# A graph network's edge kernel: two stages, edge tails and sums by source, joined into one pipeline

**Profiler page.** The page is one execution under the profiler, slowest core; times in us unless marked ns, Lnnn a source line. Parts: engine busy times, 40 slices in busy tenths (PEclk is TensorE's granted clock), DMA queues, the critical chain, the costliest instruction groups (busy, mean ns, idle before and its releaser), DMA issues. The chain is left out here.

```text
span 3701.4 us, 51227 instructions
## 1 busy us (share of the span) xinstructions
PE 2176.4 (59%) x12923; PEld 1607.5 (43%) x12923; DVE 2457.1 (66%) x5026; ACT 876.0 (24%) x2257; POOL 2081.9 (56%) x1847
## 2 busy tenths in 40 slices
PE   2667777824854349888840788677544440113874
PEld 1224555513544336666630678555444440112553
DVE  7997888847857629999953898599643333443321
ACT  0003444401100025555520344333111110000000
POOL 4866777766700017777720556211377776773776
PEclk9999999955975569999975899889655555555887
DMA  1002222311445521111111000122233333433221
GB/s 26 17 13 55 56 56 71 79 28 33 126 111 180 160 50 31 31 31 31 30 40 1 35 0 1 49 77 77 57 49 44 43 38 70 112 111 86 93 91 55
DMA packets 161633, 216.83 MB, mean 59 GB/s; under 512 B 88245, under 2 KB 103289, under 8 KB 161314
## 3 DMA queue, kind: packets, MB, share of 16 engines
q1 hardware_dynamic: 83342, 168.39, 15.0%
q0 software_dynamic: 68544, 33.77, 7.5%
q10 hardware_dynamic: 9684, 13.97, 1.0%
HBM read 164.63 MB, written 57.42 MB: 60 GB/s over the span
## 5 line engine op out<-in xcount | busy, mean ns | idle before, releaser
L1613 POOL DMA_INDIRECT XS<-T,riI x200 | 230.1, 1150 | 324.4 <-issue 317.3
L2218 POOL DMA_INDIRECT TT<-l2a_R,idY x200 | 329.0, 1645 | 131.4 <-ACT l2a_R L2205 57.9
L1945 POOL TENSOR_TENSOR l1e_Gd<-XS,LG 128x320 f32 (+1 forms) x200 | 171.2, 877 | 273.7 <-POOLq L1937 165.7
L480 POOL DMA_INDIRECT XS<-in_x_dram,srcG x200 | 271.4, 1357 | 65.9 <-issue 65.9
L480 POOL DMA_INDIRECT RO<-RT,srcG x200 | 220.8, 1104 | 104.7 <-issue 64.9
L480 POOL DMA_INDIRECT XD<-in_x_dram,dstG x200 | 221.5, 1108 | 91.3 <-issue 63.2
L2263 POOL DMA_INDIRECT XS<-TT,gI x200 | 226.1, 1131 | 72.5 <-issue 61.8
L2436 POOL DMA_INDIRECT out_dram<-l3c_R,dstS x200 | 207.4, 1037 | 88.2 <-issue 62.1
L2185 PE MATMUL l2a_pS<-l2a_R,l2a_S 128*128 128x64 f32 x400 | 136.1, 444 | 151.0 <-ACT l2a_R L2205 151.0
L1629 POOL TENSOR_TENSOR l1c_Y<-l1c_Y,attB 128x320 f32<-128x320 f32 x200 | 163.2, 816 | 94.6 <-ACT l1c_Y L1672 93.1
L908 PE MATMUL l3a_en_ps<-M,l3a_en_sfl 128*2 (+1 forms) x400 | 46.6, 309 | 287.7 <-DVEq L2285 287.7
(11 more groups left out here) (449 smaller groups left out, 6321.8 us busy)
## 6 DMA issues: line engine op xcount, KB each, us to landing
l0e_S<-srcP SPq DMA_DIRECT2D x25, 576.0 KB
l0c_s_S<-dstP SPq DMA_DIRECT2D x25, 512.0 KB
l0e_s_S<-dstP SPq DMA_DIRECT2D x25, 512.0 KB
l1c_S<-dstP SPq DMA_DIRECT2D x50, 256.0 KB
l1g_S<-dstP SPq DMA_DIRECT2D x25, 512.0 KB, 3.3
l2a_S<-srcP SPq DMA_DIRECT2D x25, 512.0 KB
l3c_s_S<-dstP SPq DMA_DIRECT2D x25, 512.0 KB
M<-in_x_dram SPq DMA_DIRECT2D x25, 448.0 KB
```

The costliest lines, as they stand in the source:

```text
L480: pool.indirect_dma_start(out=to[:, t_, :], out_offset=None, in_=table, in_offset=bass.IndirectOffsetOnAxis(ap=index[:, t_:t_ + 1], axis=0 ...
L1613: pool.indirect_dma_start(out=XS[:, t_, :], out_offset=None, in_=T1, in_offset=bass.IndirectOffsetOnAxis(ap=riI[:, t_:t_ + 1], axis=0), bo ...
L1945: last = eng.tensor_tensor(Gd[:, hf % 2, j, :, :], XS[:, bass.ds(t_, 1), :].broadcast_to([P, H, D]), LG[:, 1, bass.ds(t_, 1), :].rearrange ...
L2218: pool.indirect_dma_start(out=TT, out_offset=bass.IndirectOffsetOnAxis(ap=idY[:, t_:t_ + 1], axis=0), in_=R[:, c % 2, j, :], in_offset=Non ...
```

**Starting point.**

| | us |
|---|---|
| median of 3 runs | 3689.09 |
| the profiled execution | 3703.07 |
| its span | 3701.4 |
| DVE busy | 2457.1 (66%) |
| PE busy | 2176.4 (59%) |
| POOL busy | 2081.9 (56%) |
| ACT busy | 876.0 (24%) |
| indirect adds of `scatter_sums` (POOL), 200 | 329.0, 1.645 each |
| whole span: bytes moved | 216.83 MB |

**Task.**

```python
h = relu(layernorm(x)); x = x + L0(h)            # per-destination standard deviation
h = relu(layernorm(x))
conv = gatv2(h, edges)                           # attention, 5 heads
y = layernorm(h + conv) * ln_g + ln_b
x = x + layernorm(y + (y @ fc_w + fc_b) @ fc1_w + fc1_b) * ln1_g + ln1_b
h = relu(layernorm(x)); x = x + segment_sum(edge_weight * h[dst], src)
h = relu(layernorm(x))
x = x + relu(norm_dst * segment_sum((h * norm_src)[src], dst) @ W3 + b3)
```

**Modification.** One function, `tails_and_sums`, has turns of four stages; the fourth is the sum by source of the chunk three turns older. In a turn VectorE first finishes the messages and the masks of that chunk, then does the tail's work, then the mean and the variance of the next chunk's messages. TensorE and ScalarE do two tiles of the sum between each two steps of the tail (hooks `between`), the last two after the tail. GpSimd issues the indirect adds in the same loop as its additions. The weight multiplication goes to the small scale vector instead of the message rows. The edge rows of TT start as zeros and take only the sums; the new `edge_totals` loads them in 5 parts, adds them to XD and stores the totals. `last_layer` takes its residual rows from XD. The filler matmul of the tail between its transposes and the second product is left out, and the other fillers write to the bank `pn`. The sums have 2 PSUM banks instead of 4.

```diff
-                        zeros = M[:, :, :].rearrange("p t d -> p (t d)")[:, 0:2 * D]
-                        sp.dma_start(TT[N + NT * P:N + ER].rearrange("(p k) d -> p (k d)", k=2), zeros).then_inc(s_y, 16)
+                        zeros = M[:, :, :].rearrange("p t d -> p (t d)")[:, 0:ER // P * D]
+                        sp.dma_start(TT[N:N + ER].rearrange("(p k) d -> p (k d)", p=P), zeros).then_inc(s_y, 16)
...
                 tr(q["ph"], q["h"]).then_inc(q["h_transposed"], 1)
+            between(0)
             keep(pe, q["blank"], of_n)
             if two:
...
-            q.update(blank=keep_setup(st, name), keep=fill)
+            q.update(blank=q[blank] if blank else keep_setup(st, name), keep=fill)
...
-        def tails():
+        def tails_and_sums():
...
-                q = tail_setup(st, "l1g_t", lambda k, shape: room(shape), (3, 1, 1))
+                q = tail_setup(st, "l1g_t", lambda k, shape: room(shape), (3, 0, 1), blank="pn")
...
+                nxc = room([P, G, D]); nsq = room([P, G, D])
+                m = room([P, 2, G, D]); R = room([P, 2, G, D])
+                S1 = room([P, 2, G, P])
+                S2 = room([P, 2, G, P])
+                pS = ps_in(st, "l2a_pS", [P, 2, 512])
...
+                        turn(eng, 0, 0, True, False, False, False)
+                        turn(eng, 0, 1, True, True, False, False)
+                        turn(eng, 1, 0, True, True, True, False)
+                        turn(eng, 1, 1, True, True, True, True)
+                        with eng.Fori(2, NCH // 2) as i:
+                            turn(eng, i, 0, True, True, True, True)
+                            turn(eng, i, 1, True, True, True, True)
+                        turn(eng, NCH // 2, 0, True, True, True, True)
+                        turn(eng, NCH // 2, 1, False, True, True, True)
+                        turn(eng, NCH // 2 + 1, 0, False, False, True, True)
+                        turn(eng, NCH // 2 + 1, 1, False, False, False, True)
...
+                        def src_rows(eng, v, u):
+                            eng.wait_ge(s_sf, v + 1)
+                            eng.dma_start(S2[:, u].rearrange("p g j -> p (g j)"),
+                                          srcP[bass.ds(v * G * P, G * P)].rearrange("(a n) -> a n", a=1)
+                                          .broadcast_to([P, G * P])).then_inc(s_sr[u], 16)
...
+                        def message_var(eng, v):
+                            xin = XD[:, bass.ds(v * G, G), :]
+                            centred.chunk(v, 4)
+                            centred(eng.tensor_reduce(nms[:, 0, :], xin, AX.X, ALU.add))
+                            centred(eng.tensor_scalar(nms[:, 1, :], nms[:, 0, :], -1.0 / D, None, ALU.mult))
+                            centred(eng.tensor_tensor(nxc, xin, bc(nms[:, 1, :], 2, [P, G, D]), ALU.add))
+                            centred(eng.tensor_tensor(nsq, nxc, nxc, ALU.mult))
+                            eng.tensor_reduce(nms[:, 2, :], nsq, AX.X, ALU.add).then_inc(s_v, 1)
+                        def message(eng, v, u):
+                            t_ = bass.ds(v * G, G)
+                            scaled.chunk(v, 3)
+                            eng.wait_ge(s_sd, v + 1)
+                            scaled(eng.reciprocal(nms[:, 0, :], nms[:, 3, :]))
+                            scaled(eng.tensor_tensor(nms[:, 0, :], nms[:, 0, :], ewF[:, t_], ALU.mult))
+                            scaled(eng.scalar_tensor_tensor(m[:, u], nxc, 0.0, bc(nms[:, 0, :], 2, [P, G, D]),
+                                                            ALU.max, ALU.mult))
+                            eng.wait_ge(s_sr[u], (v - u) * 8 + 16)
+                            eng.tensor_tensor(S1[:, u], S2[:, u], bc(carF[:, t_], 2, [P, G, P]), ALU.is_equal)\
+                                .then_inc(s_m, 1)
+                            eng.wait_ge(s_m, v * 2 + 2)
+                            eng.tensor_tensor(S2[:, u], S2[:, u], bc(srcF[:, t_], 2, [P, G, P]), ALU.is_equal)\
+                                .then_inc(s_m, 1)
+                        def turn(eng, i, u, one, two, three, four):
                             w = i * 2 + u
-                            step.turn(w, TAIL_STEPS - 1, flags[2] and (flags[0] or flags[1]))
-                            tail_dve(eng, step, q, w, u, flags,
-                                     XD[:, bass.ds(w * G, G), :] if flags[0] else None,
-                                     XD[:, bass.ds(w * G - 2 * G, G), :] if flags[2] else None)
-                            if flags[2]:
-                                eng.sem_inc(s_x, 1)
-                            if flags[0] and not last_turn(i, u):
+                            if four:
+                                message(eng, w - 3, 1 - u)
+                            step.turn(w, TAIL_STEPS - 1, three and (one or two))
+                            tail_dve(eng, step, q, w, u, (one, two, three),
+                                     XD[:, bass.ds(w * G, G), :] if one else None,
+                                     XD[:, bass.ds(w * G - 2 * G, G), :] if three else None)
+                            if one and not last_turn(i, u):
                                 sums_dve(eng, *next_chunk(i, u), s)
+                            if three:
+                                message_var(eng, w - 2)
+                        dve.memset(R[:, 1, G - 1, :], 0.0).then_inc(s_m, 1)
...
+                        for w in range(NCH + 3):
+                            v = w - 3
+                            for j in range(G):
+                                if j == G // 2 and w < NCH:
+                                    pool.wait_ge(q["xb_used"], w + 1)
+                                    pool.tensor_tensor(q["XB"][:, w % 2], XD[:, w * G:(w + 1) * G, :],
+                                                       bc(cD[:, 0, :], 1, [P, G, D]), ALU.add).then_inc(q["xb_ready"], 1)
+                                if v < 0:
+                                    continue
+                                t_ = v * G + j
+                                wait_past(pool, s_y[j % 2], t_ // 2 * 16)
+                                pool.wait_ge(s_go, t_ + 1)
+                                pool.sem_inc(s_r, 1)
+                                pool.indirect_dma_start(
+                                    out=TT, out_offset=bass.IndirectOffsetOnAxis(ap=idY[:, t_:t_ + 1], axis=0),
+                                    in_=R[:, v % 2, j, :], in_offset=None, compute_op=ALU.add).then_inc(s_y[j % 2], 16)
+                        for k in range(2):
+                            pool.wait_ge(s_y[k], 8 * G * NCH)
 
                     @block.scalar
                     def _(act):
-                        def turn(eng, i, u, *flags):
+                        def rows(eng, v, u, part):
+                            if part == 0:
+                                for k in range(2):
+                                    wait_past(eng, s_y[k], (v - 1) * (8 * G))
+                            for j in range(2 * part, 2 * part + 2):
+                                eng.wait_ge(s_d, v * G + j + 1)
+                                eng.activation(R[:, u, j, :], pS[:, j % 2, 0:D], ACT.Copy).then_inc(s_go, 1)
+                        def turn(eng, i, u, one, two, three, four):
                             w = i * 2 + u
-                            tail_act(eng, q, w, u, flags)
-                            if flags[2]:
-                                eng.wait_ge(s_x, w - 1)
-                                eng.dma_start(rows[:, bass.ds(w * G - 2 * G, G), :],
-                                              XD[:, bass.ds(w * G - 2 * G, G), :]).then_inc(s_st, 16)
+                            tail_act(eng, q, w, u, (one, two, three),
+                                     between=lambda part: rows(eng, w - 3, 1 - u, part) if four else None)
+                            if four:
+                                rows(eng, w - 3, 1 - u, 3)
+                            if three:
+                                eng.wait_ge(s_v, w - 1)
+                                eng.activation(nms[:, 3, :], nms[:, 2, :], ACT.Sqrt, bias=eps[:, 0:1],
+                                               scale=1.0 / D).then_inc(s_sd, 1)
...
+                        def sums(eng, v, u, part):
+                            if part == 0:
+                                eng.wait_ge(s_m, v * 2 + 3)
+                            for j in range(2 * part, 2 * part + 2):
+                                eng.matmul(pS[:, j % 2, 0:D], S2[:, u, j, :], m[:, u, j, :], start=True, stop=False)
+                                of = R[:, u, j - 1, :] if j else R[:, 1 - u, G - 1, :]
+                                wait_past(eng, s_go, v * G + j)
+                                eng.matmul(pS[:, j % 2, 0:D], S1[:, u, j, :], of, start=False, stop=True)\
+                                    .then_inc(s_d, 1)
+                            if part == 3:
```

(183 more changed lines are left out.)

3 lines of the change are left out of this document (removed).

**Outcome.** Change in run time: -1.5%.

The joined kernel takes 3634.26 us, the median of 4 runs (3630.12 to 3637.64), against 3688.91 us for the kernel before on the same chip: a ratio of 0.9849, 95% interval 0.9833 to 0.9865. It is faster by 1.5%, 54.7 us.

What follows compares the result with a forecast made beforehand. A ring of waits through ScalarE's root was taken to bound the joined turn: 528 us of turns plus 94 gave 622, with totals 50 and 8 made 680 against 730, saving 50; predicted 3640 us, range 3565 to 3725.

Steps and rivals of the forecast that it cites:

- full turns: Joined stage: 22 full turns of 24 us, 528 us of the 680 us forecast for the changed stretch.
- a ring of waits: Joined turn: message waits for ScalarE's last-placed root, next tail for message and masks, then TensorE; 20.5 to about 28 us.
- full overlap: Joined stage: about 16.5 us of VectorE and 18.7 us of GpSimd a turn, fully overlapped, would save some 190 us.
- The clock: Joined turn: 20.5 us at TensorE's full clock, about 28 us at half; a mix and 24 us expected.
- Both bounds: The turn lengths forecast for the joined stage: 20.5 us at full clock and about 28 us at half.
- The pass of totals: New pass behind the joined stage: 13 MB behind barriers, 50 us, with 8 us of barrier and roots.
- Start, short turns and drain: Joined stage outside its 22 full turns: 94 us.
- The last function: Last function: its dropped residual loads save nothing, since its indirect stores pace it.
- The strongest way to the other side: Joined stage: clock stays low, turns take 28 us, kernel slower, near 3725 us; chance of slower 0.21.

**Why the prediction was right.**

The forecast was 3640 us and a gain of 50 us; measured were 3634 us and 54.7 us. The mechanism held. Three terms of the sum for the changed stretch were mis-sized and partly cancelled (full turns 516 us for 528, start and drain 114 for 94, totals 36 for 58: 666 for 680), so the closeness of the number is in part luck.

**The main cause of the gain.** Before, VectorE's tail work (10.1 us a chunk) and GpSimd's indirect adds (17.4 us a chunk) stood one behind the other, 27.5 us for a chunk. The first is the step between two chunks of the tails, in the timeline of the kernel before:

```profile
2471.22 0.67 DVE L771 TENSOR_REDUCE l1g_t_s<-XD 128x8 f32 x1
...
2481.31 0.67 DVE L771 TENSOR_REDUCE l1g_t_s<-XD 128x8 f32 x1
```

Joined, a chunk takes one turn of 23.5 us. Over 25 chunks and with starts and drains the stretch from the last carries before the change to the gather behind it went from 730.1 to 666.2 us, and in it are already 36 us for the new pass of totals, which adds the edge rows to the sums in the table. These 64 us come from one profiled execution of each kernel, and the one before was 14 us above its median; the medians differ by 54.7 us. Busy time of the engines hardly moved (VectorE 2457 to 2441 us), so it is overlap that shortened the kernel.

**The main cause of why it is only 1.5%: a ring of waits.** The prediction said that full overlap would bring some 190 us, and that the order of work would hold it back: the root for the next chunk's messages stands last in ScalarE's turn, the message waits for it, the next tail on VectorE stands behind the message, TensorE's transposes behind the tail. This held. With that one root moved ahead of the last four summed tiles, and nothing else changed, the turn fell from 23.6 to 19.8 us and the kernel from 3634.3 to 3562.6 us. The mean granted clock rose with it from 0.60 to 0.67, so a part of the 3.8 us may be the clock's. With all 200 indirect adds left out instead the turn stayed at 23.0 us. So the ring set the turn and GpSimd did not, though it is as busy as TensorE in this stage (349 us of 525 each).

**The clock.** The prediction put the turn at 20.5 us with TensorE at full clock and 28 us at half, saw 8 us a turn without work on it, and expected a mix and 24 us. Measured: 6.8 to 8.3 us without work ahead of the transposes, a mean granted clock of 0.60, and turns that mostly alternate between 26.0 us, with a granted clock of 0.50 to 0.56 (0.50 is 1.2 GHz), and 21.6 us, where it is 0.65 to 0.66 and rises inside the turn; the mean is 23.5 us. With 40 filler matmuls (work whose result nobody reads) in the gap instead of 3 the clock was 1.00, most turns took 19.7 us and the kernel 3574.5 us. Both bounds were thus put too high, by 0.8 us at full clock and 2 us at half, most of it in TensorE's part: of a turn of 25.8 us it has 17.2 us from the first transposes to the root, where 28 less 8.8 us for VectorE leave 19.2. Nothing in the prediction said how often either turn would come, so that 24 us lay so near 23.5 us is partly luck. The Trainium skill, in "TensorE: Matmul & The Clock Gate", section "What's actually happening", has a gate that lets the array run at 1.2 or at 2.4 GHz by how busy it has been; the trace agrees: the four transposes that open TensorE's part take 1.12 us in the full turns of the joined kernel, behind 6.8 to 8.3 us without work, and 0.60 to 0.66 us with 40 fillers, behind at most 0.9 us.

**The pass of totals: mis-sized.** The prediction gave it 50 us and 8 us for its barrier and roots. From its first roots at 2977.1 us to the first gather behind it are 36 us: 13.11 MB at a mean of 364 GB/s, with the DMA engines 90% busy. Its 50 us for 13 MB had been some 260 GB/s. It is bound by the DMA: VectorE's five additions are 2.8 us each and wait for the loads.

**Start, short turns and drain: mis-sized the other way.** The prediction gave 94 us. The stage runs from 2347 us to 2977 us, 630 us, of which 22 turns are 516 us; so these are 114 us. The term that fell short is the drain. GpSimd falls behind during the last, shorter turns, and from the last message on VectorE to the pass of totals are 38.9 us, of which 25.6 go when the adds are left out. The timeline of the joined kernel shows the last message, the last copy of a sum on ScalarE, the last add, 18 us behind that copy, and the first root of the pass of totals:

```profile
2938.22 0.20 DVE L2112 RECIPROCAL l2a_s<-l2a_s 128x8 f32<-128x8 f32 x1 [2.24 <-ACT l2a_s L2180]
...
2950.33 0.22 ACT L2170 ACTIVATE XS<-l2a_pS 128x64 f32<-128x64 f32 x1 [0.78 <-PE l2a_pS L2208]
...
2968.18 1.56 POOL L2155 DMA_INDIRECT TT<-XS,idY  x1 [0.36 <-issue]
...
2977.15 0.37 ACT L2257 ACTIVATE RC<-RC 128x200 f32<-128x200 f32 x1 [26.60 <-PEq L86]
```

The two errors, 22 us too much and 20 us too little, cancelled by luck; so the total is closer to the forecast than its parts.

**The last function.** That the dropped loads of residual rows would save nothing held: from the first gather behind the change to the end the kernel takes 622.1 us, before 619.1 us. That GpSimd's indirect stores pace this function, the reason given, was not tried.

**The strongest way to the other side** was turns of 28 us with the clock low throughout. Nine of the 22 turns took some 26.0 us, six of them with the lower level throughout (granted clock 0.50); the others were shorter.

**What to carry to other kernels.**

When two stages are joined, add up not only the busy time of each engine but one walk round the turn: an operation that stands last in one engine's program order and first in another's need closes a ring, and the turn is its length. Look in the trace for an operand that is long ready (here 9.2 us) when its reader runs, and move that reader; here moving one root was worth 72 us, more than the joining itself (54.7 us). Then price the idle gap that such a ring leaves on TensorE twice, once as time and once as clock (filling it was worth 60 us here). The two gains were not tried together.

**What the runs showed of the hardware.**

- **The clock alternates from turn to turn.** With a gap of 6.8 to 8.3 us in each turn the kernel settles into pairs of turns of 26.0 and 21.6 us. The two turns of the loop body run the same operations on alternating buffers, and with the indirect adds left out the long turns of 25.8 us fall now on the one, now on the other. With twenty fillers in the gap the clock is 0.79 over 350 us, and behind 4.1 us without work the transposes ran at 1.2 GHz (1.12 us); with forty, which leave at most 0.9 us, it is 1.00.
- **An operation on VectorE beside an addition on GpSimd.** The mask comparison of 128x1024 takes 1.22 us alone. In the kernel with the root moved one took 3.61 us. An addition of 1.86 us on GpSimd lies inside it, and an indirect DMA over each of its ends, in its timeline:

```profile
2704.44 1.82 POOL L2155 DMA_INDIRECT TT<-XS,idY  x1 [0.42 <-ACT XS L2170]
2705.04 3.61 DVE L2117 TENSOR_TENSOR XS<-XS,carF 128x1024 f32<-128x1024 f32 x1 [0.21 <-DVE XS L2114]
2705.70 1.86 POOL L2147 TENSOR_TENSOR XS<-XD,cD 128x512 f32<-128x512 f32 x1
...
2707.73 2.36 POOL L2155 DMA_INDIRECT TT<-XS,idY  x1 [0.17 <-issue]
```

The Trainium skill, "SBUF — State Buffer", section "Who interferes with whom", has one pair of ports that VectorE and GpSimd take as an exclusive lock. The trace agrees in kind: the comparison is longer by 2.4 us, more than the whole addition. Where the same kind of comparison meets an addition of 1.26 us with no indirect DMA near, at the start of the stage in the joined kernel, it takes 2.33 us. What the rest of the 2.4 us is was not tried.

- **The totals pass kept the DMA engines 90% busy.** With loads from and stores to DRAM at once its mean is 364 GB/s with start and end, and most of the 40 slices of its DMA view show between 398 and 455 GB/s:

```profile
GB/s 0 171 307 421 387 444 410 432 444 432 410 398 273 353 296 398 432 444 410 432 432 410 455 421 444 421 421 432 432 410 432 444 410 444 432 410 398 23 0 0
```
 The Trainium skill, "DMA: Bandwidth & Descriptors", section "Where 436 GB/s comes from", puts the ceiling of the ports at 435 GB/s. The trace agrees within the scatter of its slices: their highest value is 455, their usual one 410 to 444.
